# Two TensorE semaphores a step in the gather, in place of six to eight

**Profile.** How to read it: one execution, slowest core, us unless ns; L and a number is a source line. 1 busy time by engine, 2 the same in 40 slices (tenths; PEclk the granted TensorE clock), 3 DMA queues, 4 the chain that set the end, 5 groups by cost and what they waited for, 6 DMA issues and landing times.

```text
span 2489.5 us, 47082 instructions
## 1 busy us (share of the span) xinstructions
PE 2123.3 (85%) x12485; PEld 1750.2 (70%) x12485; DVE 1795.5 (72%) x6067; ACT 1279.3 (51%) x3812; POOL 1124.7 (45%) x1159
## 2 busy tenths in 40 slices
PE   3789969888888888888888976439999999999997
PEld 2466647666666565666666655439999999999997
DVE  8677768888888888888888868625555555555553
ACT  7666657666666666666666646412222222222222
POOL 0000027777777777777777734742111111111111
PEclk8899977998999999998999785569999999999999
DMA  2244334444444445444444457822222222222221
GB/s 88 84 138 121 112 104 123 132 132 131 132 132 132 132 133 137 135 131 131 132 132 126 115 50 234 267 79 36 36 36 35 35 35 35 35 35 35 35 35 28
DMA packets 148308, 245.62 MB, mean 99 GB/s; under 512 B 27873, under 2 KB 107618, under 8 KB 147286
## 3 DMA queue, kind: packets, MB, share of 16 engines
q0 software_dynamic: 62352, 142.72, 25.6%
q1 hardware_dynamic: 85702, 99.93, 13.2%
HBM read 182.39 MB, written 60.15 MB: 97 GB/s over the span
## 4 chain that ended last, share of the span: by engine, by line
PE 53%; DVE 16%; issue 14%; DVEq 5%; ACT 4%; POOL 4%; DMA 2%; SPq 0%; POOLq 0%; ACTq 0%
PE psum L1703 21%; PE psum L1736 11%; PE psum L1189 7%; DVE arena L1288 5%; DVEq L1307 3%; PE psum L515 3%; POOL expert_in L1663 3%; PE psum L1180 2%; DVE arena L1299 2%; PE psum L1197 1%; PE psum L494 1%; DVE arena L1332 1%; POOL arena L1140 1%; PE psum L1155 1%; ACT arena L586 1%
## 5 line engine op out<-in xcount | busy, mean ns | idle before, releaser
L1140 POOL DMA_INDIRECT arena<-table,arena x878 | 838.0, 954 | 281.3 <-issue 264.1
L1189 PE MATMUL psum<-arena 128*128 128x257 f32 x1756 | 585.6, 438 | 153.4 <-DVE arena L1288 118.3
L1703 PE MATMUL psum<-arena 128*128 128x128 f32 x4620 | 552.2, 276 | 0.6 <-ACT arena L1758 0.6
L1703 PEld LDWEIGHTS psum<-arena 128*128 128x128 f32 x4620 | 542.5, 192 | 6.6 <-issue 0.9
L1189 PEld LDWEIGHTS psum<-arena 128*128 128x128 f32 x1756 | 297.4, 202 | 355.1 <-issue 211.2
L1288 DVE SCALAR_TENSOR_TENSOR arena<-arena,psum 128x257 f32 x878 | 421.9, 481 | 121.8 <-issue 82.7
L1840 POOL DMA_INDIRECT out<-arena x105 | 163.1, 1554 | 666.9 <-ACT arena L1765 617.1
L1216 ACT ACTIVATE arena<-arena 128x128 f32<-128x128 bf16 x880 | 281.1, 391 | 108.7 <-DVE arena L1302 100.0
L1736 PE MATMUL psum<-arena 128*128 x1260 | 290.5, 379 | 0.8 <-ACT arena L1765 0.8
L1229 ACT ACTIVATE arena<-arena 128x128 f32<-128x128 bf16 x880 | 281.2, 391 | 7.1
L1736 PEld LDWEIGHTS psum<-arena 128*128 128x128 f32 x1260 | 230.8, 190 | 29.8 <-issue 1.2
(11 more groups left out here) (338 smaller groups left out, 3013.2 us busy)
## 6 DMA issues: line engine op xcount, KB each, us to landing
mix_inputs<-arena SPq DMA_DIRECT2D x147, 128.0 KB, 2.1
arena<-table,arena POOLq DMA_INDIRECT x878
arena<-expert_in SPq DMA_DIRECT2D x105, 129.0 KB, 2.2
arena<-in_x SPq DMA_DIRECT2D x98, 128.0 KB, 2.7
arena<-mix_inputs SPq DMA_DIRECT2D x49, 256.0 KB
arena<-in_w SPq DMA_DIRECT2D x6, 1364.0 KB, 6.4
out<-arena SPq DMA_DIRECT2D x50, 128.0 KB, 4.1
table<-arena SPq DMA_DIRECT2D x49, 129.0 KB
```

Source lines behind the costliest of these rows:

```text
L1140: pool.indirect_dma_start(rows_in[j][:, q * TW:(q + 1) * TW], None, table_d[:, :], bass.IndirectOffsetOnAxis(ap=col_all[:, t:t + 1], axis=0))\
L1189: mm(psum[4 + q][:, 0:C + 1], weight[b][:, q * P:(q + 1) * P], rows_in[g][:, q * TW:q * TW + C + 1], start=True, stop=True).then_inc(S("pr ...
L1703: last = mm(to, weights(c), xst[i % 2][:, c * P:(c + 1) * P], start=(c == 0), stop=(c == 1))
```

**Timings so far.**

| | before |
|---|---|
| median of 3 runs | 2492.05 us (2490.94 to 2492.35) |
| profiled execution | 2491.25 us |
| its span | 2489.5 us |
| TensorE busy | 2123.3 us (85%) |
| VectorE busy | 1795.5 us (72%) |
| ScalarE busy | 1279.3 us (51%) |
| GpSimd busy | 1124.7 us (45%) |
| in 800 to 900 us: TensorE, VectorE, ScalarE, GpSimd busy | 84.69, 87.64, 67.24, 75.80 us |
| granted TensorE clock in 800 to 900 us | 0.98 |

**Reference program.**

```python
h = features @ W_layer.T + b_layer
a1 = (h @ w_a1.T + b_a1)[:, 0]
a2 = (h @ w_a2.T + b_a2)[:, 0]
v = jax.nn.leaky_relu(a1[row] + a2[col], negative_slope=LEAKY_SLOPE)
m = jax.ops.segment_max(v, row, num_segments=n)
ev = jnp.exp(v - m[row])
s = jax.ops.segment_sum(ev, row, num_segments=n)
att = ev / s[row]
out = jax.ops.segment_sum(att[:, None] * h[col], row, num_segments=n)
...
x = x + _L0_gnn_ref(xn, edge_index, ...) + _L0_mix_ref(xn[None], ...)[0]
x = x + _L0_ffn_ref(_layernorm(x, axis=-1)[None], ...)[0]
```

**Modification.** TensorE no longer raises `mix_done`, `value_done`, `edge_done` and `product_done`. It raises one semaphore, `rows_added_up`, behind the last product of the step, and keeps `masked_turned` behind the transposes. The waits for the four old semaphores become waits for `rows_added_up`. VectorE waits for it once a step, ahead of its first addition, and no longer ahead of each addition.

```diff
--- before.py
+++ after.py
@@ -1133,8 +1133,8 @@
                     if i == RING - 3:
                         pool.wait_ge(S("kw_done"), 1)
 
-                    if due((i - RING + 1) * G):
-                        pool.wait_ge(S("product_done"), (i - RING + 1) * G)
+                    if due(i - RING + 1):
+                        pool.wait_ge(S("rows_added_up"), i - RING + 3)
                     for q in range(REST if i == NG - 1 else G):
                         t = i * G + q
                         pool.indirect_dma_start(rows_in[j][:, q * TW:(q + 1) * TW], None, table_d[:, :],
@@ -1154,7 +1154,6 @@
                     for c in range(2):
                         last = mm(psum[2][:, C:2 * C], mix_q[m % MS][:, c * P:(c + 1) * P], kw_sb[:, c * C:(c + 1) * C],
                                   start=(c == 0), stop=(c == 1))
-                    last.then_inc(S("mix_done"), 1)
                 m = mix_at(i - 1)
                 if m is not None:
                     pe.wait_ge(S("z_ready"), i - 3)
@@ -1162,7 +1161,6 @@
                     for c in range(2):
                         last = mm(psum[3][:, C:2 * C], mix_n[m % MS][:, c * P:(c + 1) * P], wvo_sb[:, c * C:(c + 1) * C],
                                   start=False, stop=(c == 1))
-                    last.then_inc(S("value_done"), 1)
                 if live(i, 2):
 
                     b, t = j % 2, i - 2
@@ -1179,15 +1177,16 @@
                     for q in range(G):
                         last = mm(psum[2 + b][:, 2 * q:2 * q + 2], member[b][:, q * P:(q + 1) * P], lb[b][:, q:q + G + 2:G + 1],
                                   start=True, stop=True)
-                    last.then_inc(S("edge_done"), 1)
                 if live(i, 4):
                     b, g, t = j % 2, (j - 4) % RING, i - 4
                     for q in range(REST if t == NG - 1 else G):
                         pe.wait_ge(S("weight_ready"), t * G + q + 1)
                         if due((t - 1) * G + q + 1):
                             pe.wait_ge(S("acc_done"), (t - 1) * G + q + 1)
-                        mm(psum[4 + q][:, 0:C + 1], weight[b][:, q * P:(q + 1) * P], rows_in[g][:, q * TW:q * TW + C + 1],
-                           start=True, stop=True).then_inc(S("product_done"), 1)
+                        last = mm(psum[4 + q][:, 0:C + 1], weight[b][:, q * P:(q + 1) * P], rows_in[g][:, q * TW:q * TW + C + 1],
+                                  start=True, stop=True)
+                if due(i - 1):
+                    last.then_inc(S("rows_added_up"), 1)
                 if live(i, 0):
                     b = j % 2
                     if due(i - 1):
@@ -1223,8 +1222,8 @@
                         act.wait_ge(S("weight_ready"), (t - 1) * G)
                     a(wexp[b][:, :], zarg[:, :], ACT.Exp).then_inc(S("wexp_ready"), 1)
                     act.wait_ge(S("wexp_ready"), t + 1)
-                    if due((t - 1) * G):
-                        act.wait_ge(S("product_done"), (t - 1) * G)
+                    if due(t - 1):
+                        act.wait_ge(S("rows_added_up"), t + 1)
                     for q in range(G):
                         a(weight[b][:, q * P:(q + 1) * P], hot[(j - 3) % RING][:, q * P:(q + 1) * P], ACT.Copy,
                           scale=wexp[b][:, q:q + 1]).then_inc(S("weight_ready"), 1)
@@ -1232,8 +1231,7 @@
                     b = (j - 1) % 2
                     act.wait_ge(S("max_done"), i)
                     if due(i - 2):
-                        act.wait_ge(S("edge_done"), i - 2)
-
+                        act.wait_ge(S("rows_added_up"), i - 2)
                     a(member[b][:, :], psum[b][:, :], ACT.Sign).then_inc(S("member_ready"), 1)
                     act.wait_ge(S("dm_ready"), i)
                     if due((i - RING) * G):
@@ -1259,7 +1257,6 @@
                 pm = psum[2 + b][:, 0:2 * G].rearrange("p (q c) -> p q c", c=2)
                 if part == 0:
                     gv = rows_in[(j - 3) % RING].rearrange("p (q c) -> p q c", c=TW)
-                    dve.wait_ge(S("edge_done"), t + 1)
                     if due(t):
                         dve.wait_ge(S("wexp_ready"), t)
                     v.tensor_tensor(score[:, :], pm[:, :, 0], gv[:, :, C + 1], ALU.add).then_inc(S("z_steps"), 1)
@@ -1281,7 +1278,6 @@
                     dve.wait_ge(S("acc_cleared"), 1)
                 if q == 0:
                     dve.wait_ge(S("alpha_ready"), t + 1)
-                dve.wait_ge(S("product_done"), t * G + q + 1)
                 if due(t * G + q):
                     dve.wait_ge(S("acc_done"), t * G + q)
                 here = acc[:, bass.ds(columns[q], C + 1)]
@@ -1307,12 +1303,12 @@
                     _, columns = nc.values_load_multi_w_load_instructions(
                         bt_i[0:1, ds((i - 5) * G, G)], engines=(dve.engine,), min_val=0, max_val=(NT - 1) * TW,
                         skip_runtime_bounds_check_because="the table holds first columns of buckets")
+                if due(i - 2):
+                    dve.wait_ge(S("rows_added_up"), i - 2)
                 add(i, j, 0, columns)
                 exponents(i, j, 0)
                 if live(i, 1):
                     b, t = (j - 1) % 2, i - 1
-                    if due(t - 1):
-                        dve.wait_ge(S("edge_done"), t - 1)
                     v.tensor_copy(lb[b][:, 0:G], a1t[:, ds(t * G, G)])
                 add(i, j, 1, columns)
                 exponents(i, j, 1)
@@ -1341,14 +1337,12 @@
                                            ALU.subtract, ALU.add).then_inc(S("lin_steps"), 1)
                 m = mix_at(i - 1)
                 if m is not None:
-                    dve.wait_ge(S("mix_done"), m + 1)
                     dve.wait_ge(S(f"mix_in{m % MS}"), m // MS * 32 + 32)
                     v.scalar_tensor_tensor(mix_b[m % MS], psum[2][:, C:2 * C], fac[:, m:m + 1], mix_b[m % MS], ALU.mult, ALU.add)\
                         .then_inc(S("part_ready"), 1)
                 m = mix_at(i - 2)
                 if m is not None:
                     dve.wait_ge(S("part_ready"), m + 1)
-                    dve.wait_ge(S("value_done"), m + 1)
                     v.tensor_tensor(mix_b[m % MS], psum[3][:, C:2 * C], mix_b[m % MS], ALU.add).then_inc(S("half_ready"), 1)
                 add(i, j, 3, columns)
                 if live(i, 1):
```

**After the run.** The kernel needs nearly the same time, 0.27% more.

The change made the kernel slower by about a quarter of a per cent: 2498.82 us (median of 15 runs, 2492.60 to 2504.34) against 2491.98 us (16 runs, 2490.18 to 2495.83), a ratio of 1.0027 with a 95% interval of 1.0019 to 1.0034. The prediction had 2491.5 us and no change as the likeliest case.

A forecast was written before the change was run, and what follows sets the result against it. GpSimd's 1102 us in the gather was taken as the bound. With nothing off it, nothing added by the new wait and perhaps 0 to 2 us less in the last steps, the forecast was 2491.5 us, range 2487 to 2497.

The forecast's parts named there:

- GpSimd as the floor: In the gather's 220 steps, GpSimd sets the pace: 1102 us for 878 indirect DMAs, 1.255 us a tile, 5.02 a step.
- The sum: Nothing off GpSimd's 1102 us, nothing added by the new wait, perhaps 0 to 2 us less in the last steps.
- The removed waits were nearly always met already: VectorE's dropped waits in the gather: it waited for rows and products only 0.2 and 2.3 us from 800 to 1000 us.
- Nothing is added by the wait for the fourth product: A step's first addition waits for the previous step's fourth product, ending at 810.54 us, before that addition starts at 811.51.
- The way to the slower side: Waits bunched at the step's start delay VectorE 0.05 us a step, 11 us over 220 steps: 2503 us; slower, chance 0.13.

**Why the prediction was wrong.**

**The main cause.** The kernel got slower because GpSimd's 878 indirect DMAs got longer, 844.3 us in place of 838.0, with no more waiting between them; that moved the end of the gather by 6.25 us, and the median by 6.84. They get longer where they start during VectorE's 0.69 us one-hot: 29 of them last 1.2 us or more after the change and 7 before. When the one-hot was made of four short operations, the DMAs fell to 831 to 832 us with and without the change, and the changed kernel was then the faster one, 2495.55 us against 2502.27. That the lengthening is the collision is shown by this pair and by the durations: a DMA that starts within a one-hot lasts longer by what is left of the one-hot less 0.13 us, in both kernels alike. Why more of them collide is argued further down.

**GpSimd as the floor: that it sets the pace, at 1.255 us a tile and 5.02 us a step.** This is the step that failed. The sum took GpSimd's 1102 us (838.0 busy and 264.1 of issue time) as unchanged; after the change they were 1108.1 (844.3 and 263.8). The 1.255 us is a mean that already held 6.5 us of collisions over the gather; bare, a tile costs 0.946 + 0.302 us. So the term took for fixed what depends on when VectorE does its one-hot. Nor did GpSimd set the pace alone: VectorE needed 20.00 us for its commonest four steps, GpSimd bare 19.97. The prediction saw that the two were nearly balanced and took it for a floor. The likeliest reading is that the two, so close, kept each other in a harmless position that a small gain on VectorE broke; before the change the DMA start nearest to a one-hot (to 0.3 us behind its start) was a step's fourth for 196 of 208 one-hots, after it for 104 of 207.

**The removed waits were nearly always met already, so their removal brings nothing.** Wrong for some and right for others. Waits that are already met still took time: with those for the products gone, the second addition starts 0.07 us earlier, and four steps take 19.68 us. With the waits for edge and mix products alone taken out, nothing moved (2492.45 us, 1.0003). The 0.3 us of four steps is worth nothing, since GpSimd needs 19.97, and VectorE spends it waiting: for rows 8.1 us from 400 to 1300 us in place of 0.2, and the rest for products. On the way its one-hot slides over the starts of the DMAs at the worst distances.

**Nothing is added by the wait for the fourth product, as 0.97 us stay in hand.** The margin was read at full clock (1.00 from 808 to 812 us). Where TensorE's granted clock was 0.50 (1.2 GHz), the product was late and the first addition waited up to 1.5 us, where before the change the longest such wait was 0.8. VectorE's waits for products were 26.5 us between 400 and 1300 us in place of 16.2, but with the same waits and one memset more they were 10.4 to 29.4 us, so the sum didn't clearly rise. And the conclusion held: with the wait moved 0.6 us later they all but vanished (0.7 us) and the kernel still took 2498.82 us. The way to the slower side that the prediction named, a VectorE held up by 0.05 us a step by the one wait at the step's start, isn't what happened; VectorE got ahead of its rows rather than behind.

**What is less than shown.** That VectorE's greater speed brings the collisions rests on eight profiles, in which a shorter four-step time goes with longer DMAs (19.96 us with 838.0, 19.80 with 842.3, 19.69 with 844.3, 19.57 with 849.9), and on the one brake that took hold: a memset of 84 columns a step, pure extra work, brought the changed kernel from 2498.82 to 2493.97 us. Among the kernels with the change, though, the profiles with longer DMAs are also those with the higher granted TensorE clock (0.93 to 0.97), so pace and clock aren't told apart there; from the kernel before to the changed one the clock is no rival, as it went from 0.95 to 0.94 while the DMAs got longer. Memsets of 1 and 64 columns didn't slow VectorE and didn't help: 2497.43 and 2501.07 us. These two, at an equal pace (19.69 and 19.68 us), differ by 3.6 us, nearly as much as the memset of 84 columns gained. Putting the product waits back on top of the new one overshot: 2504.79 us, VectorE setting the pace, and the DMAs busy 847.4 us in spite of the slower VectorE. So it is not speed as such but a pace unlike GpSimd's that goes with collisions. A run with VectorE at exactly its old pace and the new semaphores is missing.

**What to carry to other kernels.**

When two engines are within half a per cent of each other, a small gain on one need not be neutral: it changes where their instructions fall in time, and if they share something, it can cost more than it saves. Before pricing a change on one engine, sort the durations of the other's commonest instruction; a tail (here 1.0 to 1.4 us beside a bare 0.95) and the VectorE operation that runs when it occurs show what is shared. "Waits for nobody" is no floor until that tail is explained. Where the chain of what ended last names another engine than the idle times do, suspect a shared pace, but don't lean on the share: with VectorE's waits for edge and mix products alone taken out the kernel was as fast as before (2492.45 us), and the share of GpSimd's DMAs in that chain was 15% in place of 1%.

**What the runs showed of the hardware.**

- GpSimd's indirect DMA instruction is held up by a VectorE comparison with both operands in SBUF, if that started first: up to 1.48 us in place of 0.95, longer by the time that the comparison still had to run less about 0.13 us. A DMA that started first, or at most 0.02 us after it, is not lengthened (68 of them that started 0.1 to 0.3 us ahead took 0.95 us). The Trainium skill, page "SBUF — State Buffer", section "SBUF: two separate sides", says that the shared pair of ports is an exclusive lock, taken by a VectorE operation with two SBUF inputs only against a GpSimd operation that reads SBUF, and that whichever starts first gets it for the whole instruction while the other is blocked. By that rule the DMA that starts second waits, and the trace agrees. The other way round it does not: the 175 comparisons of the changed kernel that started while a DMA was under way took 0.684 us on average, the other 45 took 0.695, so the DMA in front held none of them up. The same page, section "Who interferes with whom", gives as inferred that such an operation leaves descriptor generation alone, as it takes only the read side; here the DMA instruction, which has its row indices in SBUF, was held up all the same. The measurement decides in both cases.
- Four VectorE operations of 128 columns with one tensor each, 0.74 to 0.80 us together, lengthened it to 1.02 us at most between 400 and 1450 us, where one of 0.69 us lengthened it to 1.48.
- A semaphore wait that is already met isn't always free on VectorE: 0.07 us at the second addition, where the product's wait went and one wait was left; a fourth wait ahead of the first addition cost another 0.07 us. Others, ahead of the small copies, cost nothing.
- A memset of one column cost VectorE between 0 and 0.02 us a step, and one of 84 columns about 0.03 (19.80 against 19.69 us in four steps).
